# A column-normalised adjacency product: three re-orderings in the first group of columns (squares of a chunk, degree additions, the wait of the whole blocks)

**Profile.** How to read it: one execution, slowest core, us unless ns; L and a number is a source line. 1 busy time by engine, 2 the same in 40 slices (tenths; PEclk the granted TensorE clock), 3 DMA queues, 4 the chain that set the end, 5 groups by cost and what they waited for, 6 DMA issues and landing times.

```text
span 788.0 us, 14448 instructions
## 1 busy us (share of the span) xinstructions
PE 779.8 (99%) x4602; PEld 687.4 (87%) x4602; DVE 770.2 (98%) x673; ACT 532.8 (68%) x886; POOL 620.8 (79%) x285
## 2 busy tenths in 40 slices
PE   9999999999999999999999999999999999999998
PEld 7888999999988888888888888888888888888886
DVE  8989999999999999999999999999999999999997
ACT  5898999986765656656676555665667665665664
POOL 5446788784486789999959669999995768999994
PEclk9999999999999999999999999999999999999999
DMA  9999999999999999999999999999999999999991
GB/s 356 393 382 360 421 386 345 349 348 353 346 332 353 346 371 394 357 359 351 358 347 338 338 333 415 363 363 352 353 360 335 343 341 350 403 368 358 350 352 54
DMA packets 53587, 277.29 MB, mean 352 GB/s; under 512 B 4400, under 2 KB 20784, under 8 KB 20784
## 3 DMA queue, kind: packets, MB, share of 16 engines
q1 hardware_dynamic: 53552, 276.84, 95.4%
HBM read 272.63 MB, written 4.19 MB: 351 GB/s over the span
## 4 chain that ended last, share of the span: by engine, by line
PE 80%; DVE 7%; issue 4%; ACT 4%; DMA 4%; SPq 0%; DVEq 0%; ACTq 0%
PE sums L925 54%; PE sums L902 25%; DMA adj_raw<-in_adj_dram 4%; DVE sums L695 4%; DVE adj_lo L677 2%; ACT adj_hi L409 2%; ACT h_all L382 1%; DVE x_sb L719 1%; ACT h_all L394 1%; PE sums L1020 1%; PE sums L967 1%; ACT h_fixed L414 0%; PE sums L982 0%; ACT h_rounded L401 0%; DVE inv_clamped L710 0%
## 5 line engine op out<-in xcount | busy, mean ns | idle before, releaser
L315 POOL TENSOR_TENSOR deg_pool<-deg_pool,adj_raw 128x512 f32<-128x512 f32 (+1 forms) x252 | 588.1, 2334 | 142.1 <-DVE sums L695 69.5
L409 ACT ACTIVATE adj_hi<-adj_raw 128x1536 fp32r<-128x1536 f32 (+1 forms) x256 | 373.6, 1459 | 240.7 <-PE sums L925 220.3
L677 DVE TENSOR_TENSOR adj_lo<-adj_raw,adj_hi 128x1536 fp32r<-128x1536 f32 (+1 forms) x256 | 448.8, 1753 | 8.6 <-ACT adj_hi L409 6.1
L925 PE MATMUL sums<-adj_hi,h_fixed 128*128 128x512 f32 x1524 | 406.8, 401 | 1.3 <-ACT h_fixed L414 1.2
L925 PEld LDWEIGHTS sums<-adj_hi,h_fixed 128*128 128x128 f32 x1524 | 267.0, 189 | 43.0 <-ACT adj_hi L409 1.9
L695 DVE TENSOR_TENSOR sums<-adj_raw,sums 128x1024 f32<-128x1024 f32 x248 | 301.8, 1217 | 0.1
L902 PEld LDWEIGHTS sums<-h_all,adj_raw 128*128 128x128 f32 x2176 | 280.8, 191 | 18.5 <-issue 0.6
L902 PE MATMUL sums<-h_all,adj_raw 128*128 (+1 forms) x2176 | 283.9, 275 | 0.2 <-ACT adj_hi L409 0.2
L925 PE MATMUL sums<-adj_lo,h_fixed 128*128 128x512 f32 x762 | 213.7, 387 | 1.6 <-DVE adj_lo L677 1.2
L925 PEld LDWEIGHTS sums<-adj_lo,h_fixed 128*128 128x128 f32 x762 | 141.4, 188 | 32.4 <-DVE adj_lo L677 4.5
L414 ACT ACTIVATE h_fixed<-h_all 128x256 fp32r (+1 forms) x254 | 102.0, 401 | 0.2 <-DVE h_all L661 0.2
(11 more groups left out here) (57 smaller groups left out, 108.9 us busy)
## 6 DMA issues: line engine op xcount, KB each, us to landing
adj_raw<-in_adj_dram SPq DMA_DIRECT2D x256, 1024.0 KB, 5.7
out_dram<-x_sb SPq DMA_DIRECT2D x3, 1024.0 KB, 8.7
x_sb<-in_x_dram SPq DMA_DIRECT2D x6, 384.0 KB, 7.4
x_sb<-in_x_dram SPq DMA_DIRECT2D x2, 768.0 KB, 9.8
out_dram<-x_sb SPq DMA_DIRECT2D x6, 128.0 KB, 1.9
x_sb<-in_x_dram SPq DMA_DIRECT2D x1, 256.0 KB, 2.8
out_dram<-x_sb SPq DMA_DIRECT2D x1, 256.0 KB, 2.3
```

Of the source, the lines that this page charges most:

```text
L315: nc.gpsimd.tensor_tensor(part, part, adj_cols, ALU.add).then_inc(pool_added, 1)
L409: nc.scalar.activation(adj_hi[:, s, 0:split_cols(g)], adj_raw[:, slot(g, i, k, RAW), 0:split_cols(g)], ACT.Copy).then_inc(hi_ready, 1)
L677: nc.vector.tensor_tensor(adj_lo[:, s, 0:cols], adj_raw[:, raw, 0:cols], adj_hi[:, s, 0:cols].bitcast(F32), ALU.subtract).then_inc(lo_read ...
L925: mm = nc.tensor.matmul(sums[:, SPLIT_BANK0 + b, 0:w], weights, moving[:, s, c:c + w], start=first and p == 0, stop=last and p == 2, skip_ ...
```

**Starting point.**

| what | value |
|---|---|
| time, median of 3 runs | 789.7 us (789.56 to 789.86) |
| profiled execution: time, span | 789.97 us, 788.0 us |
| busy in the span: PE, DVE, ACT, POOL | 99%, 98%, 68%, 79% |
| granted TensorE clock, mean | 0.999 of full speed |
| chain that ended last: PE, DVE, issue, ACT, DMA | 80%, 7%, 4%, 4%, 4% |
| HBM traffic over the span | 351 GB/s |

**Reference program.**

```python
# x: 8192 x 128, adj: 8192 x 8192 (diagonal non-zero, else sparse, all entries stored), float32
h = maximum(layernorm(x, axis=-1, eps=1e-5), 0)
msg = adj.T @ h
inv_deg = 1 / adj.sum(axis=0)          # inf -> 0
out = x + msg * inv_deg[:, None]
```

**Change tried.** It does three things, all in group 0. ACT squares the first half of chunk 3 after it has made adj_hi and h_fixed of tile 15 instead of before (k is the tile in iteration 1). On DVE the pair of degree additions without a subtraction between them is moved: tiles 13 and 14 stood together behind the subtraction of tile 15, and now tiles 16 and 17 stand together behind that of tile 18. On PE, the whole blocks wait for their tile's load alone in all of group 0, and no longer for adj_hi from iteration 3 on; the wait for adj_hi then stands behind them. With it, PE in the loop takes two waits for each tile where there was one.

```diff
@@ ACT, iteration_1()
                         wait_chunk(act, relu_ready, 2)
                         round_h(2)
-                    if k == 4:
+                    if k == 5:
                         sum_squares(3, 0, RAW // 2)
@@ DVE
             split_adj(0, 1, 5)
             add_degrees(0, 1, 3)
+            split_adj(0, 2, 0)
             add_degrees(0, 1, 4)
-            split_adj(0, 2, 0)
+            split_adj(0, 2, 1)
             add_degrees(0, 1, 5)
-            split_adj(0, 2, 1)
+            split_adj(0, 2, 2)
             add_degrees(0, 2, 0)
-            split_adj(0, 2, 2)
             add_degrees(0, 2, 1)
             split_adj(0, 2, 3)
@@ PE, multiply()
-                if g == 0 and (i is None or isinstance(i, int) and i < 3):
+                if g == 0:
                     pe.wait_ge(adj_landed[slot(g, i, k, RAW)], 16 * uses(g, i, k))
                     multiply_whole(g, i, k, first, last)
                     pe.wait_ge(hi_ready, unit(g, i, k) + 1)
```

**Effect.** The kernel needs nearly the same time, 0.15% more.

The changed kernel takes 791.4 us (median of 20 runs, 789.83 to 793.08), the kernel before 789.87 us in the same comparison (20 runs, 788.84 to 790.96). The ratio is 1.0015, with a 95% interval of 1.0009 to 1.0021: slower by about 1.2 us by this ratio (the two medians lie 1.5 us apart), where 1.2 us less was forecast.

The account below looks back on a forecast made before the run. PE was taken to set the pace, nearly, at some 3.03 us per tile. Of up to 1.74 us won at tiles 15 and 16, about 1.2 us was kept: 789.7 - 1.2 = 788.5 us, range 787.4 to 789.5.

Parts of the forecast that it names:

- The first loss: Tiles 15 and 16 take 7.80 us on PE, 1.74 over its pace, beginning with three ACT squares before tile 15's rounding.
- a late subtraction: PE idles 0.63 us for the low part at 62.19, as DVE comes late and adds two tiles' degrees in a row.
- the win: Up to 1.74 us for PE from removing both waits at tiles 15 and 16; about 1.2 us of it kept.
- the chain: Chunk 3's normalising waits for POOL's scale behind later degree additions; part of the win becomes waits in tiles 20 to 22.
- The predicted way to a slower time: Second wait per looped tile costs PE 0.055 us of register arithmetic, 2.3 us over 42 tiles, about 790.8 us; slower: 0.10.
- next to nothing: What PE's waits on landing were to win, as PE no longer waits there; no figure given.

**Why the prediction was wrong.**

The main cause of the slower time is the new order of DVE's additions and subtractions. Made alone it costs 2.3 us (792.29 us, ratio 1.0029); taken out of the change it leaves a kernel 1.1 us faster than before (788.95 us, ratio 0.9986). It does this through POOL: the scale of chunk 3 comes 1.68 us later, and ACT, which normalises with it, holds up PE at tile 20. With POOL's scale moved ahead of its degree addition, and nothing else changed back, the loss is gone (789.17 us, ratio 0.9984).

What was right:

- The first loss and its size. The prediction said that PE loses 1.74 us over tiles 15 and 16, first to the three squares ahead of tile 15's rounding and then to a late subtraction, and that the change takes both away. Those two tiles took 6.08 us instead of 7.80, and PE was 1.53 us ahead at tile 19.
- That the win would not last as it was, and where. The prediction named the chain: the normalising of chunk 3 waits for POOL's scale, which follows degree additions that the new order moves back.
- That the waits on landing would be paid nowhere in the loop's pace: PE is busy for all of the 115 us from 85 to 200 with these waits alone as without them. The predicted way to a slower time, 2.3 us of register arithmetic in PE's loop, did not happen; the loss is there in full, 792.52 us, without these waits.

The step that failed is the size put on that chain: "part of the win turns into waits in tiles 20 to 22, and I keep about 1.2 us of it". Not a part but all of it went, and 0.63 us more in the profiled execution. The prediction added up no time for POOL, and two terms were missing.

1. POOL's shift (the short product that ends the scale, behind the power) was taken to last what it lasts in the kernel before, 0.36 us. It took 1.63 us. What sets its length is the DVE subtraction in which it starts: all 80 shifts of 128x6 elements in the traces of the eight kernels start inside one and end 0.05 to 0.07 us behind it, whether that makes them 0.35 or 1.63 us long. None ran clear of a subtraction, so the length it would have alone is not known. Before, the shift met the last 0.30 us of the subtraction of tile 18. The new order puts two additions in a row behind that subtraction and so places the subtraction of tile 19 at 67.53 us, right on the shift at 67.58, which then had the whole of it to wait for. DVE's two kinds of work differ in their effect on POOL: POOL's own addition takes 1.02 us beside DVE's additions, which have one input in PSUM, and 2.32 us when it starts inside a subtraction, whose two inputs are both in SBUF. In all three kernels with the new order and the scale in its old place the shift took 1.61 to 1.63 us, and ACT waited 3.13 to 3.74 us for it. A long shift alone does no harm: with the squares alone moved it took 1.48 us as well, but it started at 66.47, ended at 67.95, and ACT came to it at 68.91. The Trainium skill has this in "SBUF — State Buffer", section "Who interferes with whom": a VectorE instruction with two SBUF inputs contends with a GpSimd instruction that reads SBUF, and the ports that they share are an exclusive lock. The trace agrees: the shift ended 0.06 us after the subtraction. So 1.27 of the 1.68 us are the longer collision, read from the trace and not tested by itself, and 0.41 us are the later addition that the prediction had in view.
2. A wait of PE was priced at its own length. In half the runs of the changed kernel the mean granted clock is 0.997 or 0.998, and these take 1.15 us longer in the median (791.74 against 790.59 us). The forecast of 788.5 us is missed by the runs at full clock too, so this is the smaller of the two terms. With DVE's order alone the trace shows how: PE is idle for 1.94 us, then the granted clock is 0.53 and 0.62 for 4 us, near the lower level, and a set of six products takes 2.59 us instead of 1.52. That PE falls to half its clock after waits for data is in the Trainium skill too, "TensorE: Matmul & The Clock Gate", section "HAM oscillation — how this bites in real kernels"; here it happened in some executions and not in others of one kernel. Of 37 runs of the three kernels with the new order and the late scale, 21 have a mean clock under 0.999; of 46 runs of the four other variants and 52 of the kernel before, none has. The link from PE's wait to the clock is seen in two traces (waits of 1.94 and 2.15 us); in the profiled execution of the changed kernel, with a wait of 1.63 us, the clock stayed up. Single runs of these kernels were long at a full clock as well (792.01, 793.25 and 794.28 us), and no trace shows why.

What stays open is the part of PE's waits on landing in the medians: alone they measured 0.8 us slower (790.64 us, interval of the ratio 1.0002 to 1.0019), on top of the other two edits 1.4 us faster (ratio 1.0015 against 1.0033). The traces do not put either at tile 22 or behind it, where these waits act: from PE's start on tile 22 to the end, the profiled executions with them take 710.90 to 711.29 us, those without 711.16 to 711.34. What the waits can win stands just ahead of that start. In the kernel before, PE waits 0.19 us for adj_hi there, which fits the prediction's "next to nothing"; with the squares alone moved it waited 0.67 us.

**What to carry to other kernels.**

When an order is changed to take a wait off one engine, follow every engine that is released by the moved work to its next meeting point, and not only the one that was waiting: here two waits of PE, 0.59 and 0.63 us, were removed, and a side chain over POOL, which had 0.96 us to spare and came 1.68 us later, became the longest one. A short instruction on POOL is priced by what DVE runs at that moment, so look up which DVE instruction it will meet after the change, and how much of that one is still to run. Work that is ready early and has a deadline, like the scale of a chunk, is better put ahead of bulk work in its queue than behind it.

**What the runs showed of the hardware.**

- POOL's shift of 128x6 elements always ended with the DVE subtraction (both inputs in SBUF) in which it started, 0.05 to 0.07 us behind it in 80 of 80 cases: it took 0.36 us when it met the last 0.30 us of one, and 1.63 us when it started 0.05 us into one. POOL's degree additions took 1.02 us beside a DVE addition with one input in PSUM.
- An idle time of PE of 1.94 us, after 12 us of unbroken work, was followed by some 4 us at 0.53 to 0.62 of the full clock, and full clock again from 78 us on. In half the executions of two of the kernels the mean clock shows no such fall: a cost that comes in some runs only.
